# GpSimd's weight splits and normalisation steps in pieces, both ends reordered, and the second max pair of a round one score step earlier

**Profile.** One profiled execution on the slowest core, in us unless ns is written; L12 is line 12 of the kernel. 1 busy time (PEld: TensorE's weight loads), 2 busy tenths in 40 slices (PEclk: granted clock), 3 DMA queues, 4 the chain that ended last, 5 costly groups with the idle time before them and its releaser, 6 DMA issues.

```text
span 3380.4 us, 53379 instructions
## 1 busy us (share of the span) xinstructions
PE 3247.6 (96%) x17904; PEld 1759.2 (52%) x17904; DVE 2537.8 (75%) x5570; ACT 1756.2 (52%) x2231; POOL 2279.0 (67%) x1679
## 2 busy tenths in 40 slices
PE   5998999999999999999999999999999999999996
PEld 4674555544555555545555555554555555555542
DVE  6887887776778767776778768776777767777783
ACT  4774445554554555454544555454554555555543
POOL 3224776686767866776767767776777767677773
PEclk9999999999999999999999999999999999999998
DMA  2223222221222212221222212221122212322120
GB/s 92 84 66 109 51 56 76 81 53 44 51 88 70 50 44 81 78 56 44 56 81 72 50 50 66 87 61 46 47 81 68 57 47 69 87 63 56 41 66 19
DMA packets 334673, 215.28 MB, mean 64 GB/s; under 512 B 178808, under 2 KB 279288, under 8 KB 333368
## 3 DMA queue, kind: packets, MB, share of 16 engines
q1 hardware_dynamic: 324896, 177.27, 20.6%
q10 hardware_dynamic: 9504, 34.61, 2.6%
HBM read 173.68 MB, written 37.03 MB: 62 GB/s over the span
## 4 chain that ended last, share of the span: by engine, by line
PE 81%; ACT 8%; DVE 4%; POOL 3%; issue 3%; DMA 1%; SPq 0%; ACTq 0%; POOLq 0%; DVEq 0%
PE pv L598 26%; PE sc L584 23%; PE mxp L568 8%; PE sc L545 8%; ACT probs L886 5%; PE sc L616 3%; PE sc L606 2%; PE sc L623 2%; PE sc L630 2%; POOL acc L1217 1%; PE sc L556 1%; PE sc L557 1%; PE sc L558 1%; PE sc L648 1%; PE sc L653 1%
## 5 line engine op out<-in xcount | busy, mean ns | idle before, releaser
L1217 POOL TENSOR_TENSOR acc<-acc,probs 128x512 f32<-128x512 f32 x1024 | 1439.9, 1411 | 504.0 <-ACT probs L886 400.3
L1079 DVE CUSTOM_DVE_ANT_0 junk<-mxp,c_all 128x512 f32<-128x512 f32 x2048 | 1329.6, 688 | 347.0 <-PE mxp L568 338.6
L886 ACT ACTIVATE probs<-sc 128x1024 f32<-128x1024 f32 x1024 | 1028.3, 1026 | 429.9 <-PE sc L584 348.2
L598 PE MATMUL pv<-probs,v_slot 128*64 128x512 f32 x4096 | 935.4, 599 | 0.0
L1098 DVE TENSOR_TENSOR acc<-acc,probs 128x512 f32<-128x512 f32 x512 | 699.5, 1366 | 67.0 <-POOL acc L1210 24.4
L1210 POOL TENSOR_TENSOR acc<-probs 128x512 f32<-128x512 f32 x256 | 324.3, 1288 | 338.1 <-ACT probs L886 338.1
L598 PEld LDWEIGHTS pv<-probs,v_slot 128*64 128x64 f32 x4096 | 271.3, 136 | 501.2 <-issue 488.8
L584 PE MATMUL sc<-q_hi,k_hi 64*128 64x512 f32 x2048 | 433.3, 418 | 35.3 <-DVE k_lo L1066 15.8
L568 PE MATMUL mxp<-k_hi,q_hi 64*128 64x512 f32 x2048 | 465.1, 449 | 0.9 <-DVE mx L1079 0.9
L584 PE MATMUL sc<-q_row,k_row 64*128 64x512 f32 x2048 | 405.8, 390 | 8.3 <-DMA q_row<-m_hi 8.3
L584 PE MATMUL sc<-q_hi,k_lo 64*128 64x512 f32 x2048 | 405.7, 391 | 0.0
(11 more groups left out here) (197 smaller groups left out, 3406.8 us busy)
## 6 DMA issues: line engine op xcount, KB each, us to landing
c_all<-c_scratch SPq DMA_DIRECT2D x128, 512.0 KB, 4.3
v_scratch<-st_val ACTq DMA_DIRECT2D x64, 512.0 KB, 2.7
v_slot<-v_scratch SPq DMA_DIRECT2D x128, 256.0 KB, 4.0
rb<-reciprocal_scratch SPq DMA_DIRECT2D x128, 256.0 KB, 3.9
q_row<-m_hi SPq DMA_DIRECT2D x1024, 0.5 KB, 2.0
w_raw<-in_W_qkv SPq DMA_DIRECT2D x64, 128.0 KB, 2.8
hid<-route_scratch SPq DMA_DIRECT2D x8, 1024.0 KB, 6.9
w_raw<-in_W_r SPq DMA_DIRECT2D x64, 64.0 KB, 2.7
```

The lines of the kernel that those rows point to most:

```text
L598: last = nc.tensor.matmul(pv[64 * h:64 * h + 64, :], v_slot[:, s, kt, 64 * h:64 * h + 64], probs[:, i, h, :], start=(kt == 0), stop=(kt == 7))
L886: nc.scalar.activation(probs[:, step % 4, :, :], sc[:, r:r + 2, :], ACT.Exp, scale=SCALE).then_inc(exp_done, 1)
L1079: nc.vector.tensor_tensor_reduce(junk[:, (at + h) % 3, :], mxp[:, (at + h) % 3, :], c_all[:, h, c * HALF:(c + 1) * HALF], -1.0, 3.0e38, AL ...
L1217: nc.gpsimd.tensor_tensor(acc[:, n % 2, half, h, :], acc[:, n % 2, half, h, :], probs[:, i, h, :], ALU.add).then_inc(add_done[half][h], 1)
```

**Old kernel.**

- median of 3 runs: 3384.94 us (3379.99 to 3386.92)
- profiled execution: 3382.39 us, span 3380.4 us
- granted TensorE clock: 0.993 of full speed
- TensorE busy: 3247.6 us (96%)
- VectorE busy: 2537.8 us (75%)
- GpSimd busy: 2279.0 us (67%)
- ScalarE busy: 1756.2 us (52%)

**Computes.**

```python
for i in range(4):                         # layers; batch 2 -> 8 stages
    q, k, val = split(h @ W_qkv[i])        # heads of 64
    kr = r @ W_r[i]
    AC = einsum('bqhd,bkhd->bhqk', q + u, k)
    BD = einsum('bqhd,khd->bhqk', q + v, kr)
    prob = softmax((AC + BD) / sqrt(64))
    vec = einsum('bhqk,bkhd->bqhd', prob, val)
    h = layer_norm(h + vec @ W_o[i]) * g1 + b1
    ff = relu(h @ W_ff1[i] + b_ff1) @ W_ff2[i] + b_ff2
    h = layer_norm(ff) * g2 + b2
out = x + h * silu(moe(xn))                # 8 experts, top 2
```

**Modification.** The split of a value weight is done in four pieces in four rounds (second unit's last to the third unit's third) instead of in one go. GpSimd takes the projection weights first in a round, and its part of the normalisation becomes three separate steps at other rounds. The second max pair of a round is issued after the first score step instead of after the second, and each matmul of a pair waits for its own bank. At the start, the first unit's max pairs follow value steps 1 to 11 instead of 5 to 15, and its maxima are sent before the value loads. For the last unit, the sums are made for one half at a time, over 64 partitions per head, and VectorE inverts all 512 columns and multiplies, with no trip through memory; the first half is finished within the unit.

```diff
-NORM_AT = [4, 5, 14, 15]
+NORM = {"square": [5, 6, 15, 16], "root": [6, 7, 16, 17], "check": [7, 8, 17, 18], "scale": [8, 8, 19, 20],
+        "correct": [8, 9, 18, 19], "rescale": [9, 10, 20, 20], "finish": [9, 10, 20, 20]}
+SPLIT_V = [(2, 3), (3, 0), (3, 1), (3, 2)]
...
+            if r == 2 and n + 1 == UNITS:
+                out.append(("last", 0))
             if r == 3 and n:
                 out += [("op", 2 * n - 2), ("op", 2 * n - 1)]
+            if r == 3 and n + 1 == UNITS:
+                out.append(("op", 2 * n))
...
-        TAIL = [(0, "sum", UNITS - 1), (1, "op", 2 * UNITS - 2), (2, "op", 2 * UNITS - 1), (3, "t", H_END),
-                (M2, "t", H_END + 1), (0, "b", H_END), (1, "f1", 8 * LAST), (2, "f1", 8 * LAST + 1),
+        TAIL = [(0, "last", 1), (M2, "t", H_END), (2, "op", 2 * UNITS - 1), (3, "t", H_END + 1),
+                (0, "b", H_END), (1, "f1", 8 * LAST), (2, "f1", 8 * LAST + 1), (3, "f1", 8 * LAST + 2), (PV, "f1", 8 * LAST + 3), (M2, "b", H_END + 1),
...
@@ sync
+            max_rows(0, 0)
             load_v(0, 0)
             load_v(0, 1)
-            max_rows(0, 0)
...
-            spread_sums(UNITS - 1)
-            spread_reciprocals(UNITS - 1)
             results(1)
...
@@ tensor
-                need(pe, mx_red, at - 1)
                 for h in range(2):
+                    need(pe, mx_red, at - 2 + h)
...
+            def last_sums(half, dst):
+                for h in range(2):
+                    pe.wait_ge(add_done[half][h], 7 * UNITS)
+                    last = nc.tensor.matmul(dst[64 * h:64 * h + 64, :], ones[:, 0:64], acc[:, (UNITS - 1) % 2, half, h, :],
+                                            start=True, stop=True)
+                last.then_inc(last_mm, 1)
...
-                if i >= 16 - FIRST_MAX:
-                    max_pair(0, i - 16 + FIRST_MAX)
+                if 0 < i <= FIRST_MAX:
+                    max_pair(0, i - 1)
...
                         scores(n, 4 * r + i)
-                        if 0 < i < len(pairs):
-                            max_pair(*pairs[i])
+                        for j in ((1,), (), (2,), (3,))[i]:
+                            if j < len(pairs):
+                                max_pair(*pairs[j])
...
@@ vector
+            def last_normalise(half, src):
+                v = vec[:, (UNITS - 1) % 2, half * HALF:(half + 1) * HALF]
+                dve.wait_ge(last_mm, half + 1)
+                dve.wait_ge(norm_done, 2 * UNITS - 2)
+                nc.vector.reciprocal(rb[:, half, :], src).then_inc(last_rec, 1)
+                dve.wait_ge(last_rec, half + 1)
+                dve.wait_ge(pv_ev, 2 * UNITS - 1 + half)
+                nc.vector.tensor_tensor(v, v, rb[:, half, :], ALU.mult).then_inc(norm_done, 1)
...
@@ gpsimd
+            def split_wv(l, piece):
+                cs = slice(piece % 2 * HALF, (piece % 2 + 1) * HALF)
...
+                if piece < 2:
+                    nc.gpsimd.tensor_tensor(wv_hi[:, cs], wv_raw[:, cs], zeros[:, :], ALU.add).then_inc(wv_chain, 1)
+                else:
+                    pool.wait_ge(wv_chain, 2 * l + piece - 1)
+                    nc.gpsimd.tensor_tensor(wv_lo[:, cs], wv_raw[:, cs], raw(wv_hi[:, cs]), ALU.subtract).then_inc(wv_split, 1)
...
-                    for i in norm_steps(n, r, 3):
-                        norm_check(i)
-                    for i in norm_steps(n, r, 5):
-                        norm_scale(i)
                     if n and r == 0 and n + 1 < UNITS:
                         split_w(n + 1)
+                    for i in norm_steps(n, r, "check"):
+                        norm_check(i)
+                    for i in norm_steps(n, r, "scale"):
+                        norm_first(i)
+                    for i in norm_steps(n, r, "rescale"):
+                        norm_scale(i)
...
-                    if s % 2 == 1 and s < LAST and (p, r) == (1, 3):
-                        split_wv((s + 1) // 2)
-            for half in range(2):
-                normalise(2 * UNITS - 2 + half)
+                    if s % 2 == 1 and s < LAST and (p, r) in SPLIT_V:
+                        split_wv((s + 1) // 2, SPLIT_V.index((p, r)))
```

More of the change, by code:

```diff
@@ L172, in build @@
         centre_done = sem("centre_ready")
+        last_mm, last_rec = sem("last_sums"), sem("last_reciprocals")
         st_chain, nm_chain, act_chain = sem("stats_chain"), sem("norm_chain"), sem("act_chain")
@@ L245, in freed, with norm_steps @@
             return {"sum": sum_cp, "op": op_add, "proj": lo_done, "lc": lx_done, "lw": lv_done, "f1": f1_act, "f2": f2_act,
[L246 to L251, removed]
+                    "v": v_ev, "b": ln_out, "last": last_rec}[kind], i + 1
+        def norm_steps(n, r, step):
+            s, at = n // PAIRS, 4 * (n % PAIRS) + r
+            return [4 * (s - 1) + k for k in range(4) if s and at == NORM[step][k]]
         def order(H):
@@ L258, in build @@
         H_END = 4 + 4 * LAST
-        TAIL = [(0, "sum", UNITS - 1), (1, "op", 2 * UNITS - 2), (2, "op", 2 * UNITS - 1), (3, "t", H_END),
-                (M2, "t", H_END + 1), (0, "b", H_END), (1, "f1", 8 * LAST), (2, "f1", 8 * LAST + 1),
-                (3, "f1", 8 * LAST + 2), (PV, "f1", 8 * LAST + 3), (M2, "b", H_END + 1), (0, "f2", 2 * LAST),
-                (1, "f1", 8 * LAST + 4), (2, "f1", 8 * LAST + 5), (3, "f1", 8 * LAST + 6), (PV, "f1", 8 * LAST + 7),
+        TAIL = [(0, "last", 1), (M2, "t", H_END), (2, "op", 2 * UNITS - 1), (3, "t", H_END + 1),
+                (0, "b", H_END), (1, "f1", 8 * LAST), (2, "f1", 8 * LAST + 1), (3, "f1", 8 * LAST + 2), (PV, "f1", 8 * LAST + 3), (M2, "b", H_END + 1),
+                (0, "f2", 2 * LAST), (1, "f1", 8 * LAST + 4), (2, "f1", 8 * LAST + 5), (3, "f1", 8 * LAST + 6), (PV, "f1", 8 * LAST + 7),
                 (M2, "t", H_END + 2), (0, "f2", 2 * LAST + 1), (1, "b", H_END + 2), (2, "t", H_END + 3),
@@ L291, in load_wv @@
             def load_wv(l):
-                need(sp, wv_split, l)
+                need(sp, wv_split, 2 * l)
                 sp.dma_start(wv_raw[:, :], a["W_qkv"][l, :, 2 * SEQ:3 * SEQ]).then_inc(wv_in, 16)
@@ L551, in values @@
                 if i % 16 == 0:
-                    pe.wait_ge(wv_split, s // 2 + 1)
+                    pe.wait_ge(wv_split, 2 * (s // 2 + 1))
                     if s >= 2:
@@ L657, in end_of_round @@
                     sums(i, dst)
+                elif kind == "last":
+                    last_sums(i, dst)
                 elif kind == "proj":
@@ L920, in _ @@
                         evacuate(n, r // 2)
-                    for i in norm_steps(n, r, 1):
+                    for i in norm_steps(n, r, "square"):
                         centred_square(i)
-                    for i in norm_steps(n, r, 2):
+                    for i in norm_steps(n, r, "root"):
                         first_rstd(i)
-                    for i in norm_steps(n, r, 4):
+                    for i in norm_steps(n, r, "correct"):
                         correction(i)
-                    for i in norm_steps(n, r, 5):
+                    for i in norm_steps(n, r, "finish"):
                         norm_finish(i)
@@ L1149, in _ @@
                             add_projected(k, bank[where])
-            reciprocals(UNITS - 1)
-            for i in range(2):
-                add_projected(2 * UNITS - 2 + i, bank[1 + i])
+                        elif kind == "last":
+                            last_normalise(k, bank[where])
+            last_normalise(1, bank[0])
+            add_projected(2 * UNITS - 1, bank[2])
             for i in range(4):
@@ L1177, in split_w @@
                 nc.gpsimd.tensor_tensor(w_lo[:, :, :], w_raw[:, :, :], raw(w_hi[:, :, :]), ALU.subtract).then_inc(w_split, 1)
[L1179 to L1187, removed]
+            def split_wv(l, piece):
+                cs = slice(piece % 2 * HALF, (piece % 2 + 1) * HALF)
+                if piece == 0:
+                    pool.wait_ge(wv_in, 16 * (l + 1))
+                    need(pool, v_mm, 32 * l)
+                if piece < 2:
[3 more added lines that the diff above has]
+                    nc.gpsimd.tensor_tensor(wv_lo[:, cs], wv_raw[:, cs], raw(wv_hi[:, cs]), ALU.subtract).then_inc(wv_split, 1)
             for e in range(EXPERTS):
@@ L1201, in _ @@
                 if e == 1:
-                    split_wv(0)
+                    for piece in range(4):
+                        split_wv(0, piece)
                     split_w(0)
@@ L1223, in norm_check, with norm_first @@
                 nc.gpsimd.tensor_tensor(n_v(half), n_v(half), n_c(half), ALU.mult).then_inc(lb_done, 1)
+            def norm_first(i):
+                half = i % 2
+                pool.wait_ge(ly_done, i + 1)
                 nc.gpsimd.tensor_tensor(n_x(half), n_x(half), n_y(half), ALU.mult).then_inc(lp_done, 1)
```

**Forecast.** TensorE, busy 96% of the span, was taken to bound the kernel between about 260 and 3280 us. Start 5, middle 8, earlier pair zero and end 8 sum to 21 us of 3384.9, so 3364 us, range 3350 to 3382.

**Outcome.** The kernel needs nearly the same time, 0.28% more.

The change made the kernel slower: 3392.75 us (3391.15 to 3396.52) against 3385.01 us (3379.99 to 3386.92), a ratio of 1.0028 with a 95% interval of 1.0019 to 1.0038. The profiled execution spans 3389.6 us against 3380.4 us. TensorE is busy 3269.2 us, 21.6 us more than before, with the same number of instructions (17904).

A forecast was written before the change was run, and what follows sets the result against it.

The forecast's parts named there:

- I count zero: Middle, earlier second max pair: a possible stall of 0.1 to 0.3 us replaces the first-exponential wait; net zero.
- The strongest way to the other side: Each of 252 rounds with a second pair stalls 0.2 us unhidden: 50 us come back, time 3414 us.
- A chance of 0.08: The chance given to the changed kernel being slower; faster had 0.80 and same 0.12.
- the parted halves: Max pairs: each matmul's own bank wait parts the halves, losing overlap; joint wait would give 3353 us, below 3365.
- Start: First score step: the 8.3 us wait for row maxima goes, but the first weighted sum meets its loads sooner; 5 us saved.
- GpSimd in pieces: Middle: splitting value weights in pieces removes three projection-weight waits, 7.7 us, and a little lateness behind; 8 us saved.
- End: Last sums to last output projections: new chain saves about 7.5 us, 8 with the first half's add off the end.

**Why the prediction was wrong.**

**The outcome and its main cause.** The kernel went from 3385.0 to 3392.8 us, where 3364 us and "faster" had been forecast. The cause is the second max pair's new place: with it alone put back, and all else as changed, the kernel took 3357.5 us, a ratio of 0.992 (0.990 to 0.994) to the kernel before. The place costs 36 us; the rest of the change brings about 27 us by the ratios, 24 us by the two profiled spans. That this is near the 21 us of the forecast's sum is in part luck: what came behind the waits for weights, 7.3 us, was hardly in that sum, and a loss of 6.3 us in the last three units was not in it either.

**The step that failed: "I count zero" for the earlier pair.** I had allowed a stall of 0.1 to 0.3 us and set it against a wait for the first exponential that TensorE was said to have already. I read that from one round, before which the last chunks were output projections, and there VectorE was at the first reduction soon. It was the wrong round to read. Before a third or fourth round with few chunks the last chunk is a projection of keys or queries. VectorE then waits for ScalarE's high part, makes the low part in 0.69 us and only then reduces the first max pair. In the third round of the seventeenth unit that reduction began 1.35 us after the first pair's matmuls (1057.60 against 1056.25). The second pair stood 0.43 us for it and the second score step behind the pair, so the round grew from 5.54 to 6.06 us. There was nothing to set against it: in the kernel before, the third score step of that round followed the second pair at the usual 0.23 us, so TensorE was not waiting for an exponential.

The Trainium skill says this of the queues (PSUM — Partial Sum Buffer, section "Engine vs sequencer instructions"): VectorE's queue is strictly first in, first out, and matmuls start and complete in program order. The traces agree: the reduction waited behind the low part although its own input was there, and the score step behind the pair.

**The strongest way to the other side was the right mechanism.** It had a stall of 0.2 us that nothing hides in each of 252 rounds (the schedule has 253), 50 us. Measured were 36 us, and not spread evenly: with the early place kept only in a unit's first two rounds the kernel took 3364.6 us, so about 29 of the 36 us belong to the third and fourth rounds. In the two traces 49 of the third and fourth rounds are longer by over 0.45 us, together by 32 us; they are exactly those before which a projection is the last chunk, and most of the others grew by less than 0.1 us. A chance of 0.08 was too small for a condition that VectorE's order in each of the four rounds of the kernel before could have settled.

**The separate wait of each matmul for its bank was left out of the sum, and it helps.** With both matmuls of a pair waiting together the changed kernel took 3412.7 us, so the separate wait is worth about 19 us in the early place. In the old place it brings nothing that shows: the score steps of the second to the 252nd round take 1360 us in all, in the kernel before and with the pair put back. The early place alone, with the joint wait, took 3442.6 us against 3382.4 us. The Trainium skill (TensorE: Matmul & The Clock Gate, section "The mechanism" of the part on packing) says that matmuls on different row groups of the array overlap. The traces agree: the score step's first matmul, on the first 64 rows, started 0.10 us behind the pair's second half, which is on the other 64 and took 0.49 us, and 0.31 us behind the pair where both halves started together. That the parted halves are the loss was a rival, and it was wrong.

**Start: right, somewhat more than forecast.** 5 us were forecast; to the end of the first round's weighted sums the kernel with the pair put back gains 7.8 us, and the four profiled kernels with the new start gain 7.4 to 10.2 us. The 8.3 us wait for the row maxima fell to 0.2 us in the changed kernel. The clock rose too: from 255 to 300 us the granted clock was 0.89 before and 1.00 after.

**GpSimd in pieces: right, more than forecast.** 8 us were forecast. All three waits of 2.6 us for the weights are gone, and the middle of the kernel with the pair put back is 13.0 us shorter; the three rounds that had the waits, with the chunks ahead of them, are 15.0 us shorter. The waits were 7.7 us of that. The rest is what came after them. In the kernel before, the granted clock was 0.50 from 751.8 to 754.8 and from 1519.8 to 1522.8 us, where two of the waits had ended at 750.3 and 1519.7, and the matmuls ran slowly (last section). Behind the third, which ended at 2288.9, TensorE stood another 1.58 us for `q_lo` in the same round, and the clock was 0.50 from 2294.6 to 2297.6 us. The pieces are made in the last round of a stage's third unit and the first three rounds of its fourth; the description of the change names each of these units one too low.

**End: right behind the last weighted sum, with one term left out that took half of it back.** 8 us were forecast, 9.3 measured there. The new chain from the last sums to the output projection was put at 7.6 us and took 6.6 (3343.68 to 3350.26); the reciprocal of 512 elements took 3.36 us where I had put 4. But the first half's reciprocal is in the last unit, and there a score step needs the bank that it reads:

```profile
3330.39 3.36 DVE L1113 RECIPROCAL rb<-sc 128x512 f32<-128x512 f32 x1 [1.24 <-POOL vec L1271]
...
3333.80 0.50 PE L590 MATMUL sc<-q_hi,k_hi 64*128 64x512 f32 x2 [2.71 <-DVE rb L1113]
...
3343.68 1.08 PE L619 MATMUL sc<-acc,ones 128*64 128x512 f32 x4
...
3344.80 3.36 DVE L1113 RECIPROCAL rb<-sc 128x512 f32<-128x512 f32 x1 [0.33 <-PE sc L619]
...
3349.04 1.22 PE L629 MATMUL sc<-vec,w_o 128*128 128x512 f32 x2 [3.69 <-DVE vec L1116]
```

This timeline of the changed kernel's end has both reciprocals, and TensorE waiting 2.71 us for the first and 3.69 us for what follows the second. With the pair put back the last three units are 6.3 us longer than before. Of that, 4.9 us belong to the last round: 0.9 us for the first half's sums, which now stand ahead of it, and 4.0 us in its score steps, with the wait (2.72 us there) and a granted clock of 0.57 soon after it (3299.5 to 3303.5 us). Another 1.2 us came in the third round of the last stage's sixth unit, where the clock was 0.57 too (3204 to 3208 us). So the new end brought between 4 and 5 us, not 8.

**What to carry to other kernels.**

Before an instruction with a wait is moved ahead in a busy engine's queue, read at which point of its own queue the other engine gets to the work waited for, and do so for each kind of round, not for one: here the same move cost nothing in some rounds and half a microsecond in others. An instruction that is off the path stays off it only behind the work that is on it. Where two matmuls on separate rows and banks each need a bank, let each wait for its own; here that was worth 19 us where the pair had to wait, and nothing that shows where it did not.

**What the runs showed of the hardware.**

A short stand of TensorE cost more than itself. Two stretches around such a stand, first of the kernel before (the wait of 2.59 us for projection weights), then of the changed kernel (a wait of 1.68 us for a reduction); the columns are the stretch, its length, the busy time of PE, PEld, DVE, ACT and POOL, the granted clock, and the share and rate of DMA.

```profile
1517.00:1520.00 3.00, 0.41 (x3) 0.26 (x2) 0.00 (x0) 0.00 (x0) 2.92 (x4) 0.94 0.00 0
1520.00:1523.50 3.50, 3.50 (x9) 2.50 (x9) 2.38 (x2) 0.69 (x1) 3.36 (x3) 0.56 0.00 0
```

```profile
912.00:915.00 3.00, 1.32 (x12) 0.77 (x8) 3.00 (x6) 1.39 (x2) 1.17 (x1) 1.00 0.84 223
915.00:919.00 4.00, 4.00 (x24) 4.00 (x26) 2.21 (x7) 1.74 (x2) 1.26 (x2) 0.65 0.13 30
```

In the second line of each the granted clock is 0.56 and 0.65, so for most of it the lower of its two levels, 1.2 instead of 2.4 GHz, soon after the stand. In the changed kernel's stretch TensorE counts as busy all the time, and its pairs of score matmuls start 0.43 us apart instead of 0.23. That round, the third of a stage's sixth unit, grew by 1.77 us against 0.54 us for the same round of the next stage, where the pair stood about as long (1.66 us) and the clock stayed up (1.00 from 1302 to 1306 us). So such a stand does not always end in the lower clock. A busy share near 100% does not rule the lower clock out; the clock's column tells.
